# Attention and FFN on eight cores: two halves for five FC1 units, four low parts on VectorE, a new order of the work

## The chip, the cores and the metric

One Trainium2 chip, all 8 cores. Each core computes one batch row of 1024 tokens and talks to no other. The metric is the device time of the slowest core in microseconds. TensorE is PE, its weight load PEld, VectorE DVE, ScalarE ACT, GpSimd POOL, SyncE SP.

## The reference

For each batch row, x is (1024, 512), with a context of the same shape. The first layer is an mLSTM with 8 heads: the layer norm of x is the query, the context is key and value.

```python
x = x + mlstm(layernorm(x), ctx, ctx, gates, ln_scale)
h = layernorm(x) * ln_gamma + ln_beta
y = silu(h @ w1 + fc1_bias)            # w1 = (fc1_q - 128) * scales[group of 128 rows], 512 x 2048
x = x + 0.5 * (y @ w2 + fc2_bias)      # w2 = (fc2_q - 128) * scales, 2048 x 512
```

In the mLSTM, the gates of all tokens are matmuls, the forget gate is summed along the sequence and a running maximum is taken; scores are weighted by the exponential of gate sums, and each head's sum is divided by a normaliser. The result is layer-normed and scaled.

## The kernel before

**Tiling.** The 1024 tokens are 8 chunks of 128 (`c`), in pairs (`n`) of 256. The mLSTM is worked out chunk by chunk with a carried `state`; gates go by pairs. FC1 is done for a pair of chunks and 256 of the 2048 hidden columns at a time: that is a unit `u`, 8 units for each pair, 32 in all. Both FFN matmuls run on fp32r in high and low parts: `h` is split into `hhi` and `hlo`, W2 into `w2h` and `w2l`, `y` into `yhi` and `ylo`.

**A unit.** FC1 has four parts `k`, one for each 128 rows of W1, because the scales change with the group. Part k is four matmuls (two column tiles, high and low) into `ypsum[k % 2]` (tile `YY`, two banks). Part 0 is taken out by ACT, with bias and scale, into `ybuf`; parts 1, 2 and 3 by DVE (`add_part`, L644), which multiplies by the scale and adds to `ybuf` in place, two instructions each. Then ACT takes tanh, DVE forms `yfull` (L674), ACT copies the high part `yhi` (L507), POOL subtracts for `ylo` (L405), and PE does FC2 in four quarters `q`, three matmuls each, into `ZZ`.

**What sets the order.** There is no scheduler at run time. Each engine walks through the same count of ticks `t`, and at each tick issues in program order what is due then; semaphores do the rest, and an engine's queue is in order. A unit begins every `UNIT` = 16 ticks, FC1 part k at tick 16u + 4k, FC2 quarter q at 16u + 38 + 4q; `FFN` gives the tick of the other steps within a unit. Steps of chunks 2 to 7 stand at `END[c] + STAGE[step][c % 2]`, gate steps at `END[2n] + GATE[step]`, those of chunks 0 and 1 at `START_AT`. FC1 begins at tick 0; all before it is the first pair's mLSTM and the loading of weights. `W1_AT` and `W2` place the conversions of the weights: `w1` from int32 by ACT (8 pieces, L588); for W2, in 16 pieces, PE broadcasts the scales (`bc`), DVE scales (`raw`, L908), ACT takes the high part (`hi`), POOL the low (`lo`). `WARM` gives numbers of extra matmuls on PE ahead of a step, whose results nobody reads. `KEYS_AHEAD` and `VALUES_AHEAD` place the later loads in SP's queue.

**What FC1 waits for.** The first FC1 waits for `hhi` and `hlo` of chunks 0 and 1. The chain to them for a chunk c is: `weigh` (DVE, scores times exponentials), `h` (PE), `hout`, `norm`, `h_stats`, `hs`, `x1`, `o_stats` (DVE), `o_rstd` (POOL), `coef` (DVE), `hn` (ACT), `hT` (PE), `hfull` and `hhi` (ACT), `hlo` (`low_part`, L291, DVE for chunks 0 and 1, POOL for the others). `upd`, `state` and `inter` carry the state from chunk to chunk; `fac` evacuates gate factors that `score` 1 waits for, since both use the tile `SC`.

**How PE is bound to the others.** Part 2 of a unit waits till ACT has read part 0, part 3 till DVE has read part 1, part 0 of the next unit till part 2 is read, and so on (L929).

## Time and profile before

| | before |
|---|---|
| median of 3 runs | 300.45 us (300.43 to 301.94) |
| profiled execution | 301.35 us |
| its span, slowest core | 299.4 us |
| cores' spans | 296.1 to 299.4 us |
| PE busy | 267.6 us, 89% |
| DVE busy | 213.9 us, 71% |
| ACT busy | 152.9 us, 51% |
| POOL busy | 131.3 us, 44% |

The profile is of the slowest core of one execution. Busy shares are means over the span; what an engine's idle time costs is seen only by who waits for whom. The line number L655 is `add_part`'s instruction, L949 FC1's matmul, L973 FC2's. The granted clock of 1.00 is TensorE at its higher level, 0.5 at its lower; a value between is a mix over the stretch.

### The profile page before, as it was taken

What the parts mean: (1) busy time and instruction counts of PE and PEld (TensorE: products, weight loads), DVE (VectorE), ACT (ScalarE), POOL (GpSimd) and SP (SyncE); (2) the same over time, 40 slices, a digit from 0 to 9 for tenths busy, and PEclk for the clock granted to TensorE, in tenths of its full rate; (3) what the DMA queues carried; (4) which work ended last, traced back from release to release, by engine and by line L of the source; (5) the groups of instructions that cost most, each with busy time, mean ns of one, the idle gap of its engine ahead of it and who ended that gap; (6) DMA issues with size and microseconds to landing.
All of it is one profiled execution on the core that took longest, in us unless ns stands there. A gap on an engine that the chain in (4) does not pass through costs nothing.

```text
span 299.4 us, 4759 instructions; the slowest of 8 cores (296.1 to 299.4 us)
## 1 busy us (share of the span) xinstructions
PE 267.6 (89%) x1656; PEld 217.2 (73%) x1656; DVE 213.9 (71%) x513; ACT 152.9 (51%) x271; POOL 131.3 (44%) x147
## 2 busy tenths in 40 slices
PE   2798997666999996699999997799999999999994
PEld 2566684454888874488888876688788888888883
DVE  1538589778867889853696968975987966775751
ACT  1444855937554449273257449443435575544340
POOL 5330214630898981255375541280744542313321
PEclk9999997975599999758999999799999999999999
DMA  5899995000003010000004100000010000010001
GB/s 155 215 288 285 303 327 167 12 0 1 2 0 107 0 35 0 1 2 0 2 35 143 36 2 0 0 0 2 1 72 0 2 0 0 2 71 1 2 0 70
DMA packets 16797, 17.55 MB, mean 59 GB/s; under 512 B 2420, under 2 KB 12660, under 8 KB 16774
## 3 DMA queue, kind: packets, MB, share of 16 engines
q1 hardware_dynamic: 16486, 16.95, 18.9%
q10 hardware_dynamic: 288, 0.31, 0.4%
q8 instruction: 13, 0.21, 0.3%
q14 instruction: 10, 0.08, 0.1%
HBM read 15.16 MB, written 2.10 MB: 58 GB/s over the span
## 4 chain that ended last, share of the span: by engine, by line
PE 68%; DVE 16%; issue 5%; ACT 4%; DVEq 3%; DMA 2%; POOL 1%; POOLq 0%
PE ZZ L973 25%; PE YY L949 19%; PE SA L1131 4%; PE SC L1054 4%; DVE ybuf L655 3%; PE SC L1082 3%; PE SC L1109 3%; DMA xr<-x 2%; DVE g_r L693 2%; PE SC L1120 2%; PE YY L927 1%; PE SA L1092 1%; PE SA L1036 1%; PE SA L1140 1%; PE SA L1095 1%
## 5 line engine op out<-in xcount | busy, mean ns | idle before, releaser
L655 DVE SCALAR_TENSOR_TENSOR ybuf<-YY,ccol,ybuf 128x256 f32<-128x256 f32 x192 | 83.5, 476 | 38.0 <-PE YY L949 26.8
L949 PE MATMUL YY<-hhi,w 128*128 128x256 f32 x256 | 73.7, 308 | 14.5 <-DVE ybuf L655 11.5
L405 POOL TENSOR_TENSOR ylo<-yfull,yhi 128x512 fp32r<-128x512 f32 x32 | 44.2, 1381 | 74.8 <-ACT yhi L507 74.7
L949 PEld LDWEIGHTS YY<-hhi,w 128*128 128x128 f32 x256 | 51.4, 201 | 26.9 <-DVE ybuf L655 17.3
L949 PE MATMUL YY<-hlo,w 128*128 128x256 f32 x256 | 69.7, 293 | 0.0
L949 PEld LDWEIGHTS YY<-hlo,w 128*128 128x128 f32 x256 | 51.7, 202 | 4.0
L973 PE MATMUL ZZ<-w2h,yhi 128*128 128x512 f32 x128 | 53.4, 417 | 0.6 <-POOL ylo L405 0.6
L973 PE MATMUL ZZ<-w2l,yhi 128*128 128x512 f32 x128 | 51.9, 406 | 0.0
L973 PE MATMUL ZZ<-w2h,ylo 128*128 128x512 f32 x128 | 51.9, 405 | 0.0
L492 ACT ACTIVATE ybuf<-YY,ccol 128x256 f32<-128x256 f32 x64 | 32.7, 565 | 35.9 <-PE YY L949 35.9
L507 ACT ACTIVATE yhi<-yfull 128x512 fp32r<-128x512 f32 x32 | 20.1, 628 | 31.3 <-DVE yfull L674 31.3
L973 PEld LDWEIGHTS ZZ<-w2h,ylo 128*128 128x128 f32 x128 | 25.2, 197 | 6.0
L973 PEld LDWEIGHTS ZZ<-w2h,yhi 128*128 128x128 f32 x128 | 25.0, 195 | 2.5 <-issue 1.4
L674 DVE SCALAR_TENSOR_TENSOR yfull<-ytanh,ybuf 128x512 f32<-128x512 f32 x32 | 25.1, 783 | 1.4 <-ACT ytanh L501 1.4
L973 PEld LDWEIGHTS ZZ<-w2l,yhi 128*128 128x128 f32 x128 | 25.1, 196 | 0.8
L501 ACT ACTIVATE ytanh<-ybuf 128x512 f32<-128x512 f32 x32 | 20.2, 632 | 5.5 <-PE ZZ L973 4.4
L472 POOL TENSOR_TENSOR w2l<-w_raw,w2h 128x512 fp32r<-128x512 f32 x16 | 21.2, 1333 | 1.8 <-ACT w2h L593 1.8
L927 PE MATMUL SC<-maskneg,identr 128*128 128x512 f32 x43 | 14.1, 477 | 5.6 <-DVE identr L627 5.6
L295 POOL TENSOR_TENSOR hlo<-hfull,hhi 128x512 fp32r<-128x512 f32 x6 | 8.4, 1395 | 20.4 <-ACT hhi L583 20.4
L1131 PEld LDWEIGHTS SA<-vaug,dmat 128*128 128x128 f32 x128 | 15.3, 192 | 0.5
L1131 PE MATMUL SA<-vaug,dmat 128*128 128x65 f32 x128 | 15.4, 273 | 0.0
L574 ACT ACTIVATE hfull<-SA,ccol 128x128 f32<-128x128 f32 x32 | 12.0, 458 | 6.4 <-PE SA L1140 6.3
(144 smaller groups left out, 414.6 us busy)
## 6 DMA issues: line engine op xcount, KB each, us to landing
w_raw<-q SPq DMA_DIRECT2D x16, 512.0 KB, 11.0
kT<-ctxT SPq DMA_DIRECT2D x4, 512.0 KB, 6.9
vaug<-ctx SPq DMA_DIRECT2D x8, 256.0 KB, 3.9
out<-xr SPq DMA_DIRECT2D x8, 256.0 KB, 2.1
xr<-x SPq DMA_DIRECT2D x7, 256.0 KB, 10.2
staged<-gate_wT SPq DMA_DIRECT2D x1, 384.0 KB
xr<-x ACTq DMA_DIRECT2D x1, 256.0 KB, 6.4
ccol<-cols ACTq DMA_DIRECT2D x1, 44.0 KB, 6.8
```

The lines of the kernel that those rows point to most:

```text
L405: pool.tensor_tensor(ylo[:, u % YD, :], yfull[:, u % YD, :], yhi[:, u % YD, :].bitcast(F32), ALU.subtract).then_inc(s_["ylo_ready"], 1)
L472: pool.tensor_tensor(w2l[:, j, :], w2_raw[:, j, :], w2h[:, j, :].bitcast(F32), ALU.subtract).then_inc(s_["w_lo"], 1)
L492: last = act.activation(ybuf[:, u % 2, js], ypsum[0][:, js], ACT.Identity, bias=b1c[:, j:j + 1], scale=s1c[:, j:j + 1])
L501: act.activation(ytanh[:, u % YD, :], ybuf[:, u % 2, :], ACT.Tanh, scale=0.5).then_inc(s_["pre_ready"], 1)
L507: act.activation(yhi[:, u % YD, :], yfull[:, u % YD, :], ACT.Copy).then_inc(s_["yhi_ready"], 1)
L574: last = act.activation(hfull[:, n % 2, k, c % PAIR * P:(c % PAIR + 1) * P], SA[:, 0, k * P:(k + 1) * P], ACT.Identity, bias=bcol[:, k:k + 1],
L655: last = dve.scalar_tensor_tensor(out=acc, in0=ypsum[k % 2][:, js], scalar=s1c[:, k * NJ + j:k * NJ + j + 1], in1=acc, op0=ALU.mult, op1=A ...
L674: dve.scalar_tensor_tensor(out=yfull[:, u % YD, :], in0=ytanh[:, u % YD, :], scalar=1.0, in1=ybuf[:, u % 2, :], op0=ALU.add, op1=ALU.mult) ...
L927: pe.matmul(bank, identr[:, :], maskneg[:, :].unsqueeze(1).broadcast_to([P, PR, P]), start=True, stop=True)
L949: last = pe.matmul(ypsum[k % 2][:, js], w1[:, k, j * P:(j + 1) * P], ht[:, n % 2, k, :], start=ht is hhi, stop=ht is hlo)
L973: last = pe.matmul(zpsum[m][:, :], yt[:, u % YD, ms], wt[:, j, :], start=False, stop=j == NJ - 1 and i == 2)
L1131: last = pe.matmul(SA[:, e, pr * VW:(pr + 1) * VW], dmat[:, c % 2, e, pr, :], vaug[:, c % VV, pr, e * VW:(e + 1) * VW], start=True, stop=True)
```

## The change

**Halves.** In the five units 20, 23, 25, 27 and 29 the sum is formed in two halves. ACT takes part 2 out as well, with scale only, into a new tile `vhalf` (`part2a`). DVE adds part 3 to `vhalf` and no longer part 2 to `ybuf`. POOL adds `vhalf` to `ybuf` (`vadd`), and tanh waits for that. These units have ticks of their own (`FFN_H`). The semaphore counts of parts follow (`act_parts`, `dve_parts`).

**Low parts.** In the units 3, 23, 29 and 31 DVE subtracts for `ylo`, at tick 37 of the unit, and POOL doesn't.

**Order.** `START_AT`, `STAGE`, `GATE`, `FFN`, `WARM` and the weight steps have new ticks, mostly by one to ten. `y` stands at tick 24 instead of 25, part 2 on DVE at 12 instead of 13. `w1` conversions are spread from tick -70 to -35 (before: -86 to -72), which puts the last three behind `G_act` 1, the last two behind `hn` 0. `hn` 1 is put behind `hhi` 0 and one `w2h`, `hlo` 1 on DVE before `state` 1, `raw` 7 and `raw` 8. SP issues its first loads in another order. Loads of later keys and values move in SP's queue. 61 warming matmuls instead of 67.

**Space.** The row of gate biases lies in a staging tile, `epsrow` is half as wide and broadcast.

```diff
-END = [None, None, 102, 125, 185, 232, 313, 361]
+END = [None, None, 102, 125, 185, 233, 313, 360]
...
-    ("gmax", 0): -130, ("x_rstd", 3): -130, ("T", 3): -130, ("arg", 0): -128, ("T_act", 2): -124, ("side_a", 0): -124,
-    ("T_act", 3): -112, ("ln_bc", 0): -110, ("exps", 0): -108, ("side_b", 0): -108, ("side_c", 0): -108,
-    ("rside", 0): -108, ("exp", 0): -102, ("arg", 1): -102, ("ET", 0): -102, ("lin", 0): -100, ("ln_sb", 0): -98,
-    ("rside", 1): -98, ("exp", 1): -92, ("fl", 0): -92, ("kg", 0): -92, ("weigh", 0): -88, ("fac", 0): -88,
-    ("score", 1): -88, ("weigh", 1): -86, ("state", 0): -84, ("hout", 0): -82, ("upd", 0): -80, ("kg", 1): -80,
-    ("h", 0): -78, ("norm", 0): -78, ("hint", 1): -74, ("inter", 1): -72, ("h_stats", 0): -68, ("h", 1): -66,
-    ("hs", 0): -64, ("G_act", 1): -62, ("hout", 1): -60, ("G", 1): -58, ("h_rstd", 0): -58, ("x1", 0): -54,
-    ("norm", 1): -50, ("o_rstd", 0): -50, ("hn", 0): -48, ("o_stats", 0): -46, ("h_stats", 1): -44, ("coef", 0): -42,
-    ("hs", 1): -40, ("hfull", 0): -36, ("x1", 1): -30, ("o_stats", 1): -30, ("h_rstd", 1): -28, ("upd", 1): -28,
-    ("hn", 1): -24, ("hT", 0): -22, ("o_rstd", 1): -20, ("hhi", 0): -16, ("coef", 1): -14, ("hlo", 0): -12,
-    ("hT", 1): -12, ("state", 1): -10, ("hfull", 1): -8, ("decay", 1): -6, ("hhi", 1): -4, ("hlo", 1): 4,
-    ("r", 0): 16, ("r", 1): 36,
...
+    ("side_c", 0): -104, ("exp", 0): -104, ("rside", 0): -102, ("arg", 1): -102, ("ET", 0): -102, ("lin", 0): -100,
+    ("ln_bc", 0): -98, ("rside", 1): -92, ("fl", 0): -92, ("weigh", 0): -90, ("score", 1): -88, ("fac", 0): -86,
+    ("weigh", 1): -86, ("exp", 1): -84, ("state", 0): -84, ("hout", 0): -82, ("kg", 0): -80, ("norm", 0): -78,
+    ("ln_sb", 0): -76, ("hint", 1): -76, ("h", 0): -74, ("upd", 0): -68, ("h_stats", 0): -68, ("inter", 1): -64,
+    ("kg", 1): -64, ("hs", 0): -60, ("h_rstd", 0): -56, ("h", 1): -54, ("hout", 1): -54, ("G", 1): -52,
+    ("x1", 0): -52, ("G_act", 1): -46, ("norm", 1): -46, ("o_stats", 0): -46, ("h_stats", 1): -42, ("hn", 0): -42,
+    ("coef", 0): -40, ("hs", 1): -38, ("o_rstd", 0): -38, ("x1", 1): -36, ("h_rstd", 1): -34, ("hfull", 0): -30,
+    ("upd", 1): -28, ("o_stats", 1): -26, ("o_rstd", 1): -26, ("hT", 0): -24, ("hhi", 0): -18, ("decay", 1): -14,
+    ("hn", 1): -12, ("coef", 1): -12, ("hT", 1): -10, ("hlo", 0): -8, ("hfull", 1): -6, ("hhi", 1): -6,
+    ("hlo", 1): -6, ("state", 1): -4, ("r", 0): 12, ("r", 1): 54,
...
 FFN = {
-    "part0": 0, "part1": 8, "part2": 13, "part3": 15, "tanh": 17, "y": 25, "yhi": 25, "ylo": 23,
-    "fc2": 38, "z": 41,
+    "part0": 0, "part1": 8, "part2": 12, "part3": 15, "tanh": 17, "y": 24, "yhi": 25, "ylo": 23, "fc2": 38, "z": 41,
+    "low": 37,
 }
-W1_AT, W1_STEP = -86, 2
-W2 = {"bc": -41, "raw": -36, "hi": -16, "lo": 2}
+W1_AT, W1_STEP = -70, 5
+W2 = {"bc": -41, "raw": -38, "hi": -14, "lo": 3}
...
 WARM = {
-    ("T", 0): 8, ("T", 1): 5, ("T", 2): 17, ("arg", 0): 2, ("arg", 1): 5, ("h", 0): 1, ("upd", 0): 4, ("h", 1): 4,
-    ("hT", 0): 2, ("hT", 1): 13, ("score", 0): 6,
+    ("T", 0): 11, ("T", 1): 4, ("T", 2): 7, ("arg", 0): 2, ("arg", 1): 5, ("upd", 0): 2, ("h", 1): 5, ("hT", 0): 5,
+    ("hT", 1): 11, ("score", 0): 9,
 }
-KEYS_AHEAD, VALUES_AHEAD = -52, 10
+HALVES = [20, 23, 25, 27, 29]
+LOW_DVE = [3, 23, 29, 31]
+FFN_H = {
+    "part2a": 9, "vadd": 9, "part3": 16, "tanh": 19, "y": 26, "yhi": 27, "ylo": 26,
+}
+KEYS_AHEAD, VALUES_AHEAD = -34, 14
...
+                u = unit_due("vadd", t)
+                if u >= 0:
+                    if more(pool, "part_dve", dve_parts(u, 3)):
+                        pool.wait_ge(s_["part_dve"], dve_parts(u, 3))
+                    pool.tensor_tensor(ybuf[:, u % 2, :], ybuf[:, u % 2, :], vhalf[:, :], ALU.add).then_inc(s_["v_ready"], 1)
                 u = unit_due("ylo", t)
-                if u >= 0:
+                if u >= 0 and u not in LOW_DVE:
...
+                u = unit_due("part2a", t)
+                if u >= 0:
+                    if more(act, "fc1_part", 4 * u + 3):
+                        act.wait_ge(s_["fc1_part"], 4 * u + 3)
+                    if more(act, "v_ready", halves_before(u)):
+                        act.wait_ge(s_["v_ready"], halves_before(u))
+                    for jj in range(JU):
+                        j, js = u % UB * JU + jj, slice(jj * R, (jj + 1) * R)
+                        last = act.activation(vhalf[:, js], ypsum[0][:, js], ACT.Copy, scale=s1c[:, 2 * NJ + j:2 * NJ + j + 1])
+                    last.then_inc(s_["part_act"], 1)
...
                     j, js = u % UB * JU + jj, slice(jj * R, (jj + 1) * R)
-                    acc = ybuf[:, u % 2, js]
+                    acc = vhalf[:, js] if half else ybuf[:, u % 2, js]
...
+                u = unit_due("low", t)
+                if u in LOW_DVE:
+                    if more(dve, "yhi_ready", u + 1):
+                        dve.wait_ge(s_["yhi_ready"], u + 1)
+                    dve.tensor_tensor(ylo[:, u % YD, :], yfull[:, u % YD, :], yhi[:, u % YD, :].bitcast(F32),
+                                      ALU.subtract).then_inc(s_["ylo_dve"], 1)
```

SP's first loads, in order, before: `x` 2, `x` 3, `w1` 0 to 3, `k` 1, `v` 1, `w1` 4, `w2` 0, `w1` 5, 6, `x` 4, `w1` 7, `x` 5, `w2` 1, `x` 6, `w2` 2 to 4, `x` 7, `w2` 5 to 7. After: `w1` 0, `x` 2, `x` 3, `w2` 0, `v` 1, `w1` 1, 2, `x` 4, `w2` 1, `k` 1, `w2` 2, `w1` 3, `w2` 3, `x` 5, `w1` 4 to 6, `x` 6, `w1` 7, `w2` 4 to 6, `x` 7, `w2` 7.

## Rows read from the trace of the kernel before

**Rows 1.** Windows: busy us and count of each engine, granted clock, DMA share, GB/s.
```profile
60.30:82.00 21.70, 16.66 (x76) 13.50 (x77) 17.70 (x44) 12.35 (x22) 8.14 (x7) 0.62 0.00 1
...
112.00:130.00 18.00, 12.74 (x60) 9.45 (x58) 14.59 (x39) 11.42 (x21) 6.25 (x5) 0.82 0.00 1
...
180.00:195.00 15.00, 11.52 (x59) 9.42 (x58) 13.57 (x33) 10.26 (x21) 3.27 (x3) 0.89 0.00 0
...
195.00:288.00 93.00, 92.82 (x608) 79.49 (x607) 68.79 (x158) 46.18 (x85) 37.39 (x31) 1.00 0.03 12
```

**Rows 2.** Waits of PE, whole span: total us, times, longest.
```profile
PE YY L949 <- DVE ybuf L655: 11.5, 8, 2.2
```

**Rows 3.** Waits of PE between 195 and 288 us.
```profile
PE YY L949 <- ACT ybuf L492: 0.2, 1, 0.2
```

**Rows 4.** Cores: span and mean granted clock.
```profile
core 3: 299.4 us, clock 0.937
...
core 5: 296.1 us, clock 0.954
```

**Rows 5.** Timeline of PE: first FC1 matmul of units 0, 20 and 30.
```profile
60.30 0.35 PE L949 MATMUL YY<-hhi,w 128*128 128x256 f32 x1 [2.44 <-DVE hlo L295]
...
230.88 0.39 PE L949 MATMUL YY<-hhi,w 128*128 128x256 f32 x1
...
279.34 0.28 PE L949 MATMUL YY<-hhi,w 128*128 128x256 f32 x1
```

**Rows 6.** Timeline of PE ahead of FC1: `h` 0, a warming block, `hT` 1.
```profile
36.17 1.89 PE L1131 MATMUL SA<-vaug,dmat 128*128 128x65 f32 x16
...
52.59 3.15 PE L927 MATMUL YY<-maskneg,identr 128*128 128x512 f32 x13
...
55.58 0.60 PE L1140 MATMUL SA<-ident,hn 128*128 128x128 f32 x4
```

**Rows 7.** Timeline of DVE: `hout` 0, two `raw`, `hlo` 0, `state` 1, `hlo` 1, part 1.
```profile
38.10 0.17 DVE L801 TENSOR_TENSOR nrms<-SA,hint 128x8 f32<-128x8 f32 x1 [1.73 <-PE SA L1131]
...
47.66 1.27 DVE L908 SCALAR_TENSOR_TENSOR w_raw<-w_raw,ZZ 128x512 f32<-128x512 int32 x2
...
55.09 0.69 DVE L295 TENSOR_TENSOR hlo<-hfull,hhi 128x512 fp32r<-128x512 f32 x1 [0.72 <-ACT hhi L583]
...
56.29 0.42 DVE L791 TENSOR_TENSOR state<-state,SC 128x260 f32<-128x260 f32 x1
...
58.79 1.37 DVE L295 TENSOR_TENSOR hlo<-hfull,hhi 128x512 fp32r<-128x512 f32 x1 [0.88 <-ACT hhi L583]
...
62.19 0.88 DVE L655 SCALAR_TENSOR_TENSOR ybuf<-YY,ccol,ybuf 128x256 f32<-128x256 f32 x2 [1.43 <-ACT ybuf L492]
```

**Rows 8.** Timeline of ACT: six `w1` conversions, `hn` 0, `hfull` 0, `hn` 1.
```profile
35.58 5.78 ACT L588 ACTIVATE w<-w_raw 128x1024 fp32r<-128x1024 int32 x6
...
48.68 0.80 ACT L552 ACTIVATE hn<-hx,ocoefs,orstds 128x512 f32<-128x512 f32 x1
...
52.32 1.51 ACT L574 ACTIVATE hfull<-SA,ccol 128x128 f32<-128x128 f32 x4 [2.84 <-PE SA L1140]
...
53.71 0.82 ACT L552 ACTIVATE hn<-hx,ocoefs,orstds 128x512 f32<-128x512 f32 x1
```

**Rows 9.** Timeline at the end: y's low part of unit 31, and FC2 behind it.
```profile
291.68 1.28 POOL L405 TENSOR_TENSOR ylo<-yfull,yhi 128x512 fp32r<-128x512 f32 x1 [2.36 <-ACT yhi L507]
...
293.11 0.47 PE L973 MATMUL ZZ<-w2h,yhi 128*128 128x512 f32 x1 [0.62 <-POOL ylo L405]
```

**Rows 10.** Line L674 on DVE: min/median/max ns, first and last start.
```profile
L674 DVE SCALAR_TENSOR_TENSOR yfull<-ytanh,ybuf x32: 677/681/1704, 74.8 to 290.2; 128x512 f32<-128x512 f32 x32
```

**Rows 11.** Line L463 on POOL: min/median/max ns, first and last start.
```profile
L463 POOL TENSOR_TENSOR kg<-vaug,fac x7: 1047/1049/1057, 32.1 to 197.4; 128x512 f32<-128x512 f32 x7
```

**Rows 12.** The page's groups: part 0 on ACT (busy us, mean ns).
```profile
L492 ACT ACTIVATE ybuf<-YY,ccol 128x256 f32<-128x256 f32 x64 | 32.7, 565 | 35.9 <-PE YY L949 35.9
```

**Rows 13.** The page's GB/s moved in 40 equal slices of the span.
```profile
GB/s 155 215 288 285 303 327 167 12 0 1 2 0 107 0 35 0 1 2 0 2 35 143 36 2 0 0 0 2 1 72 0 2 0 0 2 71 1 2 0 70
```

More of the change, by code:

```diff
@@ L50 @@
-    "h_stats": (-39, -40), "hs": (-34, -36), "o_rstd": (-24, -33), "x1": (-28, -27), "o_stats": (-22, -24),
-    "coef": (-17, -15), "hn": (-20, -17), "hT": (-10, -11), "hfull": (-10, -12), "hhi": (-4, -8), "hlo": (-13, -10),
-    "r": (13, 23),
+    "x_stats": (-198, -193), "x_rstd": (-191, -197), "q_norm": (-177, -187), "T_act": (-149, -173), "T": (-161, -174),
+    "rside": (-74, -73), "decay": (-66, -66), "inter": (-68, -67), "kg": (-66, -68), "hint": (-64, -63),
+    "arg": (-64, -61), "exp": (-61, -63), "score": (-64, -60), "weigh": (-60, -57), "upd": (-50, -53),
@@ L53 @@
+    "state": (-45, -48), "h": (-56, -50), "hout": (-47, -47), "norm": (-56, -53), "h_rstd": (-39, -39),
+    "h_stats": (-42, -41), "hs": (-37, -36), "o_rstd": (-23, -29), "x1": (-24, -26), "o_stats": (-21, -24),
+    "coef": (-17, -15), "hn": (-18, -17), "hT": (-10, -11), "hfull": (-11, -11), "hhi": (-2, -6), "hlo": (-15, -8),
+    "r": (24, 23),
 }
 GATE = {
-    "G": -102, "G_act": -104, "cum": -92, "gmax": -91, "side_a": -91, "side_b": -85, "side_c": -83, "lin": -79,
-    "exps": -83, "fl": -76, "fac": -71, "ET": -71,
+    "G": -102, "G_act": -104, "cum": -92, "gmax": -92, "side_a": -92, "side_b": -85, "side_c": -83, "lin": -79,
@@ L961, in fc2 @@
                         pe.wait_ge(s_["yhi_ready"], u + 1)
-                    if more(pe, "ylo_ready", u + 1):
-                        pe.wait_ge(s_["ylo_ready"], u + 1)
+                    low = sum(v in LOW_DVE for v in range(u + 1))
+                    if u in LOW_DVE:
+                        pe.wait_ge(s_["ylo_dve"], low)
+                    elif more(pe, "ylo_ready", u + 1 - low):
+                        pe.wait_ge(s_["ylo_ready"], u + 1 - low)
                 if j == 0:
```

95 lines of the change are left out of this document (56 added, 39 removed).

## The prediction

> **What bounds the kernel now.** I read the busy time and the granted clock by stretch first [rows 1], then who keeps TensorE (PE) waiting [rows 2, 3], then the cores side by side [rows 4], then the timeline of each engine at the places that came out of this [rows 5 to 9]. In the 93 us from 195 to 288, PE is busy 92.82 us at clock 1.00 [rows 1] and waits 0.2 us for ScalarE (ACT) [rows 3]: there PE alone is the bound. PE is not the bound in three stretches. From 60.3 to 82 it is busy 16.66 of 21.7 us at clock 0.62, from 112 to 130 12.74 of 18 us at 0.82, from 180 to 195 11.52 of 15 us at 0.89. In each of them VectorE (DVE) is 81% to 90% busy [rows 1], and over the span PE waits 11.5 us, eight times, for DVE's `add_part` [rows 2]. These are the stretches in which gates of a pair are worked out on DVE between parts of FC1. Before 60.3 us there is no FC1 at all: it starts when DVE's `hlo` of chunk 1 has landed [rows 5, 7]. So time can be won in four places: the start of FC1, the three DVE stretches, the clock behind them, and the end.
>
> **The base.** The profiled execution took 301.35 us for a span of 299.4; the median of the runs is 300.45, 0.9 less. I sum against 301.35 and carry the sum over to 300.45. The time is that of the slowest core, and cores differ by 3.3 us: core 3 takes 299.4 at mean clock 0.937, core 5 296.1 at 0.954 [rows 4].
>
> **Halves.** Each of units 20, 23, 25, 27, 29 takes two `scalar_tensor_tensor` off DVE (0.88 us the pair, [rows 7]), gives ACT two reads of PSUM (2 x 565 ns = 1.13 us by part 0's row) [rows 12] and GpSimd (POOL) one 128x512 add. The add has no row; the nearest are `kg`, same shape, f32 out, 1.05 us [rows 11], and the y low part, 1.28 us [rows 9]. I take 1.05. The five units lie between 230.88 and 279.34 us [rows 5], where PE is the bound: 5 x 0.88 = 4.4 us of DVE time bring nothing except the 0.2 us of idle [rows 3], so 0 to -0.2, taken -0.1. What must not come late is the chain to FC2. The add waits for part 3 on DVE; it puts 1.05 us ahead of tanh and takes the 0.88 us of part 2 out of the chain. y, its high part and its low part follow. POOL's `ylo` of the unit before stands ahead of the add (tick 7 against 9), and ACT's part 2 stands ahead of the high part of the unit before, which delays that by at most 1.13 us. POOL is only 37.39 of 93 us busy there [rows 1], and FC2 of a unit starts 38 ticks after its FC1: ten units take 48.46 us [rows 5], 4.85 us for 16 ticks, so 11.5 us. If that cover is gone, a late unit costs up to 1.1 us, five of them 5.5: I keep up to +1 in the range.
>
> **y's low part by DVE.** Of the units 3, 23, 29 and 31, the last one is on the path: POOL's `ylo` runs from 291.68 to 292.96, PE resumes at 293.11 [rows 9]. DVE is idle there. The same subtraction on DVE takes 0.69 us undisturbed (`hlo`, 128x512, fp32r out, [rows 7]) against 1.28, so PE resumes at 292.5: -0.6; PE had been idle since about 292.3, so no more than 0.8 is to be had. Bounds -0.8 to -0.5, taken -0.6. Units 23 and 29 lie in the stretch in which PE is full: 0. Unit 3 puts 0.69 us on DVE just ahead of the coefficients of chunk 2, at about 111 us (an estimate by its tick), and takes 1.28 us off POOL. DVE enters its full stretch at 112, so the bounds are 0 to +0.7; the 1.28 us off POOL, which is busy nearly all of 80 to 110, speak for the lower end: taken +0.1.
>
> **The start of FC1, followed.** (a) DVE now does `weigh` 0 before `fac`, and `score` 1 on PE waits for `fac`; that puts `score` 1 about 0.5 us later (an estimate). But `h` 0 no longer stands behind four warming matmuls and `upd` 0: it starts at about 34.3 rather than 36.17 [rows 6]. `upd` 0 follows behind two warming matmuls (37.1), and DVE's `state` 0 stands ahead of `hout` 0, so `hout` 0 starts at 37.6 rather than 38.10 [rows 7]: -0.5. (b) Until 48.85 DVE runs without a gap, so that holds. `x1` of chunk 1 passes one `raw` (0.64 us a piece, [rows 7]), `o_stats` 1 gets two ahead of it, and ends at 50.8, as before. (c) On ACT `w1` conversion 5 (0.96 us each [rows 8]) now stands ahead of `hn` 0, and 6 and 7 ahead of `hfull` 0: `hn` 0 49.65 rather than 48.68. `hT` 0 on PE was late anyway (it waited behind `bc` 2, `upd` 1, `bc` 3), `hfull` 0 starts at 52.35: nothing changes against 52.32 [rows 8]. (d) `hn` 1 now follows `hhi` 0 and a `w2h`, at 54.85 rather than 53.71. `hT` 1 used to wait for 13 warming matmuls till 55.58 [rows 6], though `hn` 1 had ended at 54.5; now it waits for `hn` 1 and 11 of them, 55.95: +0.4. (e) `hhi` 1 follows `hfull` 1 directly, without the `w2h` between them (-0.5), and DVE's `hlo` 1 stands ahead of `state` 1. In the kernel before, `hlo` 1 took 1.37 us, with a POOL subtraction beside it, where its twin took 0.69 [rows 7]; now POOL has no high part of W2 ready then. FC1 starts at 59.5 rather than 60.30: -0.8. With `hlo` disturbed again it is -0.1. Bounds: -1.6 (the warming block ends early) to +1.3 (next part).
>
> At (e) the trace and a rule meet. `yfull` on DVE, with two inputs in SBUF, takes 0.68 us at the median and 1.70 at worst [rows 10]. By the Trainium skill (SBUF — State Buffer, Who interferes with whom) a DVE instruction with two SBUF inputs and a GpSimd instruction that reads SBUF exclude each other, one with at most one SBUF input isn't touched. That speaks against this change: it trades `add_part` from PSUM, which isn't touched, for POOL adds that can block `yfull`. By the rule the price is at most 1.05 us for each add.
>
> **From there to 82 us.** At the start of FC1 DVE has `state` 1 and `raw` 7 still to do, 0.42 + 0.64 = 1.1 us more than before [rows 7]. But it then waited 1.43 us for ACT [rows 7], and this work and `raw` 9 fit in there. `raw` 12 moves ahead of `lin` 1 and so 0.64 ahead of part 1 of unit 1, which PE waits for; a later `raw` is done already when its turn would come. Bounds -0.7 to +0.7, taken 0. The stretches at 112 and 180 keep their order but for a tick here and there: PE's waits there stay. DMA: `k`, `v` 1, `x` 4 and `W2` move ahead of most of `W1`. The last `W1` piece comes behind about 9.7 MB rather than 7.6, at 39 us rather than 32 by the rate of the page [rows 13], and is needed at about 51: hidden.
>
> **Sum.** -0.8 (start) + 0 (to 82) + 0.1 (unit 3) - 0.1 (halves) - 0.6 (end) - 0.2 (slightly earlier DVE work in the stretches, between 0 and the 0.5 us that `y` one tick earlier could bring) = -1.6. 301.35 - 1.6 = 299.75 for an execution like the profiled one, and 300.45 - 1.6 = 298.85, said as 298.9, for the median.
>
> **Rivals.**
> 1. *Forecast*, 298.9, own range 297.3 to 300.3: 0.45.
> 2. *The clock comes with it.* On core 5 the clock is higher and the span 3.3 us shorter with the same program [rows 4]. If the earlier start leaves fewer gaps ahead of FC1 on all cores, the slow ones go the way of core 5: 298.9 - 3.3 = 295.6. For it: 0.62 and 0.82 in the DVE stretches [rows 1]. Against: the gaps inside these stretches stay. 0.13.
> 3. *The change doesn't do what it says*: DVE time is freed where it isn't wanted, the start gains nothing, and only the end is left. 300.45 - 0.6 = 299.9; bounds 299 to 301. 0.19.
> 4. *Slower, by the start.* In the kernel after, `hlo` 1 stands in DVE's queue ahead of `state` 1, `raw` 7, 8 and 9, so whatever delays `hn` 1 delays all of it. Three conversions (2.9 us) stand in the path of chunk 0, where (c) gave them a cover of 2.2 us (49.48, end of `hn` 0, to 51.63). If `hT` 0 is ready at 50.4 but G's evacuation on ACT ends later than I put it, `hfull` 0, `hhi` 0 and `hn` 1 each move out by the same. With 1.3 us at the start of FC1, 1.0 of DVE work behind it that then isn't covered, and 0.5 of lower clock: 300.45 + 2.8 - 0.6 = 302.6. It decides once `hn` 1 starts after 56.2, 1.3 later than in (d). 0.16.
> 5. *The shared port.* By the row of `yfull`, 1.0 us at worst for each of five adds, part of it on the path only if PE then waits: 300.45 + 1.5 = 302.0. 0.07.
>
> **Chances and range.** About 0.5% is what a measurement of this kernel can tell from no change, so faster is under 298.95 and slower over 301.95. Faster: 0.29 of case 1, all of case 2 (0.13), 0.03 of case 3, together 0.45. Same: 0.16 of case 1, 0.15 of case 3, 0.02 of case 4, together 0.33. Slower: 0.14 of case 4, all of case 5 (0.07), 0.01 of case 3, together 0.22. Range: from case 2 to case 4, 295.5 to 302.4.
>
> **What will show it.** Start of FC1: first L949 matmul at 59.5 (case 4: after 61). Unit 3: DVE subtraction near 111 us, no PE wait of its own. Halves: PE waits in the last 90 us stay under 0.5 us. The end: PE resumes 0.6 us earlier relative to the last FC1 matmul. Clock from 60 to 82: 0.6 again (case 2: 0.7 or more). I am wrong if PE's waits for `add_part` at 112 or 180 change by more than 1 us, since I found nothing that moves them.

## The result: the typical core gets faster, the slowest one slower

The kernel after takes 302.04 us (median of 16 runs, 301.33 to 302.46), the kernel before 300.85 in the same series: ratio 1.0032, 95% interval 1.0019 to 1.0045. That is 1.2 us slower where 1.6 faster was forecast, and within 0.5% of no change. The profiled execution of after took 301.89 us for a span of 299.7 on its slowest core, core 1. Executions in which one die ran at a lower clock and longer throughout are left out of every time and ratio here.

The views that answer to [rows 1, 2, 3], for the profiled core of after. First windows, columns as in [rows 1]:

```profile
59.10:82.00 22.90, 16.34 (x77) 13.16 (x78) 19.55 (x46) 12.86 (x23) 9.13 (x7) 0.69 0.00 1
112.00:130.00 18.00, 11.74 (x60) 8.87 (x59) 16.05 (x43) 11.84 (x23) 6.64 (x8) 0.89 0.01 1
180.00:195.00 15.00, 12.24 (x60) 9.36 (x58) 11.96 (x30) 9.67 (x19) 2.56 (x2) 0.89 0.00 0
195.00:288.00 93.00, 92.18 (x606) 79.99 (x607) 66.33 (x153) 50.80 (x96) 40.66 (x34) 1.00 0.03 12
```

Then PE's waits over the whole span (total us, times, longest):

```profile
PE YY L997 <- DVE ybuf L695: 14.4, 9, 2.8
```

From 195 us on little has changed: PE is full but for 0.8 us. PE's waits for `add_part` have grown from 11.5 to 14.4 us, by 1.4 of it between 60 and 82 us (4.6 to 6.0) and by 1.0 between 108 and 130. In the 93 us DVE has 2.46 us less to do, ACT 4.62 and POOL 3.27 more; a wait of 0.6 us for `add_part` and one of 0.3 for `hn` are new there.

None of this tells why the time rose. Two views do. The first is the list of cores; before had its cores from 296.1 to 299.4 [rows 4]:

```profile
core 0: 295.2 us, clock 0.952
core 1: 299.7 us, clock 0.937
...
core 4: 299.6 us, clock 0.937
...
core 7: 295.3 us, clock 0.952
```

Four cores are at 295.2 to 295.7, below every core of before, and two are over 4 us longer. Over all runs (16 of after, 29 of before in the next series) the median core of a run fell from 297.6 to 296.6 us, and the slowest core of a run rose from 298.6 to 299.9. The slow ones are not the same cores each time: in this execution 1 and 4, in the next run 1, 3, 5, 6 and 7.

The second view is the granted clock behind the DVE stretch, core 1 and then core 7 of after (columns as above):

```profile
118.00:122.00 4.00, 2.08 (x14) 1.81 (x14) 3.83 (x12) 3.12 (x5) 0.77 (x1) 1.00 0.01 2
122.00:126.00 4.00, 2.06 (x10) 1.14 (x8) 3.47 (x12) 0.00 (x0) 1.25 (x2) 0.98 0.00 0
126.00:130.00 4.00, 2.55 (x8) 1.80 (x9) 3.03 (x10) 3.05 (x6) 2.31 (x2) 0.50 0.00 0
130.00:134.00 4.00, 4.00 (x29) 3.69 (x30) 1.74 (x5) 2.77 (x6) 0.87 (x2) 0.50 0.00 0
134.00:138.00 4.00, 4.00 (x15) 3.23 (x15) 1.60 (x4) 0.63 (x1) 4.00 (x4) 0.50 0.00 0
```

```profile
118.00:122.00 4.00, 2.60 (x12) 2.37 (x13) 3.71 (x14) 2.49 (x4) 1.35 (x2) 0.78 0.01 2
122.00:126.00 4.00, 2.83 (x11) 1.54 (x10) 3.48 (x10) 0.22 (x1) 0.66 (x1) 0.80 0.00 0
126.00:130.00 4.00, 3.17 (x14) 2.33 (x15) 2.71 (x10) 3.46 (x7) 2.93 (x2) 0.63 0.00 0
130.00:134.00 4.00, 4.00 (x34) 3.57 (x34) 2.61 (x7) 2.66 (x6) 1.18 (x2) 0.94 0.00 0
134.00:138.00 4.00, 4.00 (x33) 3.25 (x32) 2.63 (x5) 1.73 (x2) 3.89 (x6) 1.00 0.00 0
```

On both cores PE is idle for 1.2 to 1.9 of the 4 us up to 126. On core 1 the clock then is 0.50, the lower of its two levels (1.2 GHz), for 12 us, in eight of which PE is full; on core 7 it is back at 1.00 by 134. Core 7 had its low clock earlier, 0.78 and 0.80 from 118 to 126, where PE waits for DVE in any case: units 4 to 6 take 30.3 us on both cores. Core 1 was at 1.00 and 0.98 there and has the low clock where PE is the bound. What decides which of the two a core gets, the runs don't show.

To tell such stretches from the rest I take, on each core of a profiled execution, the starts of the first FC1 multiplication of units in PE's timeline, and their differences. The last row ends with PE's last multiplication, about 3 us before the end of the span. Median of the 8 cores in us, with the ends in brackets where cores differ:

| stretch | before | after | order alone + filling (e14) | before + filling (e13) | after + filling (e9) |
|---|---|---|---|---|---|
| start of FC1 | 58.4 (57.7-60.3) | 59.6 (58.7-60.0) | 59.1 (59.0-60.1) | 58.3 (58.0-60.3) | 59.2 (58.4-59.7) |
| units 0 to 3 | 36.6 (36.0-37.3) | 36.8 (36.6-38.1) | 38.0 (36.7-38.1) | 37.0 (36.0-37.4) | 37.9 (36.7-38.1) |
| units 4 to 6 | 30.7 | 30.3 | 31.1 | 30.7 | 30.4 |
| unit 7 | 13.7 (11.2-13.8) | 11.5 (10.7-14.6) | 9.2 | 9.2 | 9.2 |
| units 8 to 12 | 34.0 | 34.4 | 34.4 | 34.0 | 34.4 |
| units 13 to 19 | 56.1 | 55.8 | 55.9 | 56.2 | 55.9 |
| units 20 to 23 | 20.2 | 19.7 | 20.3 | 20.2 | 19.7 |
| units 24 to 30 | 32.9 | 33.0 | 32.9 | 32.9 | 33.0 |
| unit 31 to PE's end | 12.2 | 11.6 | 12.2 | 12.2 | 11.6 |

From unit 8 on all cores of a kernel agree within 0.3 us, and after is 1.1 us shorter there than before. What sets cores apart is the start, units 0 to 3 and unit 7, and a core that draws 14.6 in unit 7 is the one that is timed.

### The profile page after: what moved, and what is told of

Same layout as the page of the kernel before. It is cut to its first block, busy times and chain, and to the rows that moved or that the text cites. A ratio compares the mean times of both kernels' runs of the same rounds, so it can differ in the third digit from the quotient of the medians.

```text
span 299.7 us, 4754 instructions; the slowest of 8 cores (295.2 to 299.7 us)
## 1 busy us (share of the span) xinstructions
PE 264.1 (88%) x1650; PEld 215.4 (72%) x1650; DVE 211.2 (70%) x507; ACT 157.9 (53%) x281; POOL 131.3 (44%) x148
## 4 chain that ended last, share of the span: by engine, by line
PE 63%; DVE 19%; issue 5%; DVEq 4%; POOL 4%; ACT 4%; POOLq 0%; ACTq 0%
PE ZZ L1024 24%; PE YY L997 16%; DVE ybuf L695 4%; PE SA L1182 4%; PE SC L1160 3%; PE SC L1133 3%; PE SC L1105 2%; PE YY L973 2%; DVE g_r L739 2%; PE SC L973 2%; PE SC L1171 1%; DVE w_raw L954 1%; PE SA L1146 1%; PE SA L1143 1%; PE SA L1191 1%
## 5 line engine op out<-in xcount | busy, mean ns | idle before, releaser
L695 DVE SCALAR_TENSOR_TENSOR ybuf<-YY,ccol,ybuf 128x256 f32<-128x256 f32 x172 | 74.9, 477 | 33.5 <-PE YY L997 23.7
L997 PE MATMUL YY<-hhi,w 128*128 128x256 f32 x256 | 72.7, 304 | 17.4 <-DVE ybuf L695 14.4
L432 POOL TENSOR_TENSOR ylo<-yfull,yhi 128x512 fp32r<-128x512 f32 x28 | 36.3, 1296 | 69.2 <-ACT yhi L546 69.2
L1024 PE MATMUL ZZ<-w2l,yhi 128*128 128x512 f32 x128 | 51.1, 399 | 0.0
L1024 PEld LDWEIGHTS ZZ<-w2h,ylo 128*128 128x128 f32 x128 | 24.6, 192 | 5.8
L540 ACT ACTIVATE ytanh<-ybuf 128x512 f32<-128x512 f32 x32 | 20.2, 632 | 7.3 <-PE ZZ L1024 4.3
L714 DVE SCALAR_TENSOR_TENSOR yfull<-ytanh,ybuf 128x512 f32<-128x512 f32 x32 | 22.3, 696 | 2.4 <-ACT ytanh L540 2.4
L973 PE MATMUL SC<-maskneg,identr 128*128 128x512 f32 x38 | 12.2, 467 | 5.5 <-DVE identr L666 5.5
L310 POOL TENSOR_TENSOR hx<-hx,nrms 128x512 f32<-128x512 f32 x6 | 6.8, 1130 | 21.0 <-DVE nrms L865 21.0
## 6 DMA issues: line engine op xcount, KB each, us to landing
w_raw<-q SPq DMA_DIRECT2D x16, 512.0 KB, 11.5
xr<-x SPq DMA_DIRECT2D x7, 256.0 KB, 10.7
```

Source lines behind the costliest of these rows:

```text
L432: pool.tensor_tensor(ylo[:, u % YD, :], yfull[:, u % YD, :], yhi[:, u % YD, :].bitcast(F32), ALU.subtract).then_inc(s_["ylo_ready"], 1)
L540: act.activation(ytanh[:, u % YD, :], ybuf[:, u % 2, :], ACT.Tanh, scale=0.5).then_inc(s_["pre_ready"], 1)
L695: last = dve.scalar_tensor_tensor(out=acc, in0=ypsum[k % 2][:, js], scalar=s1c[:, k * NJ + j:k * NJ + j + 1], in1=acc, op0=ALU.mult, op1=A ...
L714: dve.scalar_tensor_tensor(out=yfull[:, u % YD, :], in0=ytanh[:, u % YD, :], scalar=1.0, in1=ybuf[:, u % 2, :], op0=ALU.add, op1=ALU.mult) ...
L973: pe.matmul(bank, identr[:, :], maskneg[:, :].unsqueeze(1).broadcast_to([P, PR, P]), start=True, stop=True)
L997: last = pe.matmul(ypsum[k % 2][:, js], w1[:, k, j * P:(j + 1) * P], ht[:, n % 2, k, :], start=ht is hhi, stop=ht is hlo)
```

## Experiments

Eighteen kernels ran. "Old order" is START_AT, STAGE, GATE, END, FFN, W1, W2, WARM, KEYS_AHEAD and SP's loads of the kernel before, in the code of the kernel after. Each time is a median; each ratio compares the means of the runs with those of the kernel before in the same series, so where the runs fall into two groups the two differ.

### Parts of the change

**e1_order_only**, the new order with neither halves nor low parts on DVE:

```diff
-HALVES = [20, 23, 25, 27, 29]
-LOW_DVE = [3, 23, 29, 31]
+HALVES = []
+LOW_DVE = []
```


> The new order alone: no halves, all low parts by POOL again. Theory A (the order costs, the halves and the low parts gain): the last stretch from the first FC1 matmul of unit 31 to the end is 12.1 us again, unit 20 to 24 takes 20.2 again, so 1.2 us slower than the changed kernel, about 303.2 us, and FC1 starts at 59 to 60 us. Theory B (the halves or the low parts cost through the shared port or a longer chain, the order is harmless): 300 to 301 us.

302.38 us, 1.0052 (1.0034 to 1.007). A's stretches came as said (20.3 us for units 20 to 23, 12.2 from unit 31 to PE's end), its time didn't: 302.4 and not 303.2. **e2_old_order**, the reverse: both lists as in the change, all tables and loads as before.

```diff
-END = [None, None, 102, 125, 185, 233, 313, 360]
+END = [None, None, 102, 125, 185, 232, 313, 361]
...
-KEYS_AHEAD, VALUES_AHEAD = -34, 14
+KEYS_AHEAD, VALUES_AHEAD = -52, 10
```


> The order of the kernel before, with the five halves and the four low parts by VectorE of the change. Theory A: 300.85 - 1.2 = 299.6 us, FC1 starts at 57.7 to 58.6 on most cores. Theory B: at or above 302 us.

303.66 us, 1.0089 (1.0064 to 1.0113): dearer than either kernel. **e3_old_low_only** is e2 without the halves:

```diff
-HALVES = [20, 23, 25, 27, 29]
+HALVES = []
```


> The order of the kernel before, no halves, low parts of units 3, 23, 29 and 31 by VectorE. The last FC1 unit to the end shrinks by 0.6 us and nothing else moves: 300.2 us. If unit 3 costs its 0.69 us in VectorE's full stretch, 300.9. The difference to the old order with halves is what the halves are worth: 0.1 by my prediction, 0.6 by the stretch from unit 20 to 24 of the changed kernel.

300.63 us, 0.9982 (0.9964 to 1.0001). The four low parts alone make nearly no time, although seven cores of e3's profile have spans of 292.9 to 295.8 us: the eighth (298.2) took 14.5 for unit 7. Over its twelve executions the median core is 3.5 us below that of before (294.1 against 297.6), the slowest 0.1. By time the halves cost 3.0 us in the old order; the segments show 1.2 of it (units 20 to 23: 21.4 against 20.2). The rest I can't place: e2's profiled execution took 301.6 us, 2.1 below its median. **e4_new_start** takes START_AT, WARM, W1, W2 and SP's loads from the change and nothing else:

```diff
-    ("hn", 1): -24, ("hT", 0): -22, ("o_rstd", 1): -20, ("hhi", 0): -16, ("coef", 1): -14, ("hlo", 0): -12,
+    ("upd", 1): -28, ("o_stats", 1): -26, ("o_rstd", 1): -26, ("hT", 0): -24, ("hhi", 0): -18, ("decay", 1): -14,
...
-W1_AT, W1_STEP = -86, 2
+W1_AT, W1_STEP = -70, 5
```

> Only the ticks of chunks 0 and 1, the warming matmuls, the weight steps and the first loads are new; no halves, no low parts by VectorE, the order of chunks 2 to 7 is that of before. Theory C (the loss is at the start): FC1 starts 1.1 us later on the median core, 302 us or more. Theory D (the loss comes after, from the new place of steps of chunks 2 to 7): FC1 start late all the same but the stretches behind it as before, so 301 or less once the slow cores catch up.

300.99 us, 1.002 (1.0005 to 1.0035). That is D's time, and not by D's account: FC1 starts at 59.1 (58.2 to 60.0), units 0 to 3 take 38.0 instead of 36.6, and unit 7, near which nothing was moved, takes 9.3 to 11.1 us instead of 11.2 to 13.8 and hides most of the loss. So a change at the start also shifts what is drawn at unit 7. **e8_new_loads** has of this only the loads and conversions:

```diff
-W1_AT, W1_STEP = -86, 2
-W2 = {"bc": -41, "raw": -36, "hi": -16, "lo": 2}
+W1_AT, W1_STEP = -70, 5
+W2 = {"bc": -41, "raw": -38, "hi": -14, "lo": 3}
```


> The kernel before with only SP's order of the loads and the places of the conversions of the weights (W1_AT, W1_STEP, W2) as in the change; the places of the start and the warming multiplications are the old ones. FC1 started at a median of 58.3 us in before and 59.1 in e4_new_start, which has both. Theory A, the later loads and conversions cost the time: FC1 starts at 59.0 to 59.5, the time is 301 to 301.8. Theory B, it is the new places of the start: FC1 starts at 58.0 to 58.5, the time is 300.3 to 301.

302.57 us, 1.0055 (1.0036 to 1.0074). FC1 starts at 60.14 (59.2 to 60.8) where before has 58.39, and it and the time are later than A said: the new loads and late conversions cost 1.8 us of the start, and the new places win 1.1 of them back. It is the conversions' place and not the landing of the loads: on core 3 ACT runs three conversions (2.93 us) ahead of `hn` 0 and two behind it without idle time, `hT` 0 waits 1.91 us for `hn` 0, and `hfull` 0 follows the conversions at once.

### Why halves cost in the old order

The timelines of POOL, ACT, DVE and PE of core 5 of e2, from unit 20's addition on (start, us, engine and line, what it does, in brackets the wait before it):

```profile
237.64 1.29 POOL L427 TENSOR_TENSOR ybuf<-ybuf,vhalf 128x512 f32<-128x512 f32 x1
```
```profile
238.97 0.64 ACT L541 ACTIVATE ytanh<-ybuf 128x512 f32<-128x512 f32 x1 [2.07 <-POOL ybuf L427]
240.57 0.81 ACT L592 ACTIVATE hn<-hx,ocoefs,orstds 128x512 f32<-128x512 f32 x1 [0.96 <-DVE ocoefs L944]
```
```profile
239.64 0.69 DVE L715 SCALAR_TENSOR_TENSOR yfull<-ytanh,ybuf 128x512 f32<-128x512 f32 x1 [1.73 <-ACT ytanh L541]
240.25 0.15 DVE L943 TENSOR_SCALAR ocoefs<-orstds 128x1 f32<-128x1 f32 x1
```
```profile
241.53 0.30 PE L1192 MATMUL SA<-ident,hn 128*128 128x128 f32 x1 [1.51 <-ACT hn L592]
```

The addition holds tanh for 2.07 us, `yfull` holds DVE's queue for 1.73, and `coef` of chunk 7, ready long before, stands behind it at the same tick, 346. So `hn` and `hT` are late and PE waits 1.51 us where it is otherwise full. **e7_coef_earlier** moves that one step:

```diff
 START_AT = {
+    ("coef", 7): 345,
```


> Old order with all five halves and four low parts (as e2_old_order, 303.7), with one step moved by one place: coef of chunk 7 stands at tick 345, ahead of yfull of unit 20 on VectorE, instead of at 346 behind it. Theory A, the halves cost 1.2 us in the old order because VectorE waits for the later tanh of unit 20 with coef, and so hn and hT of chunk 7, queued behind it: units 20 to 23 take 19.6 to 20.2 us instead of 21.4, and the time falls by 1.2 to 1.8, to 302.2 (301.5 to 302.8). Theory B, the halves are dear by themselves (two conversions by ACT and an addition by POOL of 1.29 us): 21.4 stays and the time is 303.5 to 304.

301.35 us, 1.0014 (0.9989 to 1.0039), 2.3 below e2; units 20 to 23 take 20.4 instead of 21.4. On DVE `coef` now runs from 238.17 on, ahead of `yfull`, and no wait for it is left; PE waits 0.4 us for `hn`:

```profile
238.23 1.07 DVE L945 TENSOR_SCALAR ocoefs<-orstds,omvs 128x2 f32<-128x2 f32 x1
239.98 0.69 DVE L716 SCALAR_TENSOR_TENSOR yfull<-ytanh,ybuf 128x512 f32<-128x512 f32 x1 [0.68 <-ACT ytanh L542]
```

A's account holds; the 20.4 is 0.2 above its range, and 0.2 above the 20.2 without halves. The change itself has `coef` 7 at 345; this is the room that its new order makes.

### The clock, with the waits filled

The waits of PE for `add_part` are filled with multiplications nobody reads, into a half of SA that is free there:

```diff
+                if t in FILL:
+                    sa_free(t, "T")
+                    for _ in range(FILL[t]):
+                        pe.matmul(SA[:, 1, :], identr[:, :],
+                                  maskneg[:, :].unsqueeze(1).broadcast_to([P, PR, P]), start=True, stop=True)
                 u, k = divmod(t, UNIT)
```

**e5_fill_low** is e3, **e6_fill_after** is the change, both with

```diff
+FILL = {100: 8, 108: 7, 112: 9}
```

> Old order with the four low parts on VectorE (as e3_old_low_only), plus 24 multiplications without a reader (512 columns, into SA's second half) on TensorE in its three waits for add_part between about 116 and 127 us: 8 ahead of FC1 unit 6 part 1, 7 ahead of part 3, 9 ahead of unit 7 part 0. Theory A, the slowest core is slow by its clock after that stretch (from unit 7's start to unit 8's: 10.7 us on six cores of e3_old_low_only, 12.3 and 14.5 on the others): with TensorE kept busy the clock doesn't fall, all eight cores take 10.7 or less, the spans of the cores come within 1 us of each other and the time is 296 to 298.5. If they also avoid the low clock that all cores still show at 124 to 130, 295 or less. Theory B, the long unit 7 is made by waits and not by the clock: the filling only delays FC1 by what of it outlasts a wait, 0 to 1 us, and the time is 300.6 to 301.6, with the cores as far apart as before.

> The changed kernel with the same 24 filling multiplications at the same places. Theory A: all cores take 10.7 us or less from unit 7 to unit 8 (14.5 on the two slowest of the changed kernel), so the time falls by about 3.8 from 302.0, to 297.5 to 299. Theory B: no fall, 302 to 303.

299.56 us, 0.9907 (0.987 to 0.9944), and 300.32, 0.995 (0.9918 to 0.9982). Unit 7 takes 9.2 us on all sixteen cores, less than the 10.7 of after's best. But the time missed A's numbers, since the same chance turned up at the next gate stretch: on two cores of e5 and three of e6, unit 15 takes 13.4 us instead of 8.9. The single executions show it too: three of e6's twelve took 296.6 to 296.9 us and nine 300.1 to 300.5, with nothing between. **e9_fill_both** fills that stretch too.

```diff
-FILL = {100: 8, 108: 7, 112: 9}
+FILL = {100: 8, 108: 7, 112: 9, 228: 8, 236: 2, 240: 9}
```

> The changed kernel with the 24 filling multiplications of e6_fill_after and 19 more in the waits of the next gate stretch (8 ahead of FC1 unit 14 part 1, 2 ahead of part 3, 9 ahead of unit 15 part 0). In e6_fill_after all cores took 9.3 us for unit 7, but three of eight then took 13.4 for unit 15 against 8.9 on the others. Theory A, each such stretch leaves the clock to chance and the slowest core sets the time: unit 15 takes 8.9 or less on all cores, the cores end within 1.5 us of each other, and the time falls from 300.3 to 296.5 (296 to 297.5). Theory B, the clock is low for another reason (it comes a fixed time after the first filling, or the power of the cores together asks for it): some cores still show a stretch of 4 us at the low clock, at unit 15 or later, and the time is 299.5 to 301.

296.93 us, 0.9866 (0.9853 to 0.9879); all cores from 293.7 to 294.9. Core 0 at that stretch, in e6 and then in e9:

```profile
186.00:190.00 4.00, 1.93 (x11) 1.45 (x11) 3.62 (x11) 1.21 (x3) 0.48 (x2) 0.93 0.00 0
190.00:194.00 4.00, 4.00 (x22) 2.94 (x20) 0.94 (x4) 1.65 (x3) 2.71 (x2) 0.50 0.00 0
```
```profile
186.00:190.00 4.00, 4.00 (x22) 3.40 (x21) 3.66 (x10) 0.81 (x3) 0.96 (x1) 1.00 0.00 0
190.00:194.00 4.00, 4.00 (x37) 3.21 (x35) 2.42 (x9) 1.95 (x4) 3.14 (x2) 1.00 0.02 4
```

Only work without a reader was added, so PE had more to do and not less, and 5.1 us went. The low clock in these two stretches comes from PE's waits; theory B (power, or a fixed time behind the first filling) falls. By the Trainium skill (TensorE: Matmul & The Clock Gate, HAM oscillation — how this bites in real kernels) waits that bring the low rate back are paid for each time they recur; the trace agrees in part: unit 7 takes 10.7 to 14.6 us against 9.2 and, once its waits are filled, unit 15 up to 13.4 against 8.9, but not every core pays at each, and not the same.

### The change without the chance

**e13_fill_before** and **e14_fill_order** have e9's filling in the kernel before and in the new order alone.

> The kernel before with the 43 filling multiplications of e9_fill_both, nothing else of the change. Its slowest cores lose 4.4 us of their unit 7 (13.6 to 9.2) and keep the rest. Theory A, the change's own terms are a gain once no core is slow by its clock: this comes out 0.5 to 1.5 us above e9_fill_both (296.9), at 297.4 to 298.5. Theory B, the terms cancel (start and units 0 to 3 1.5 dearer, unit 3's low part, halves and the tail 2.3 cheaper, the rest even): within 0.4 of 296.9.

> The new order alone, without halves and low parts on VectorE, with the same 43 filling multiplications. By the segments of the cores without a low clock, the low part of unit 3 is worth 1.0, the halves 0.7 and the tail 0.6 in this order: 2.3 above e9_fill_both, 299.2 (298.7 to 299.7), and above e13_fill_before by 1 to 2. If halves and low parts only moved the clock's chance: 297 to 297.5.

296.38 us, 0.9846 (0.983 to 0.9862), and 298.53, 0.9921 (0.9908 to 0.9934), 0.2 below what was expected of the order. The kernel before with filling can't be told from the change with filling (296.93; the intervals overlap): B's account, the terms cancel, at 0.1 us outside B's range. The order alone costs 2.1 us; halves and low parts bring 1.6 of that back. **e17_low_three** and **e18_halves_only** each add one part to e14:

```diff
-LOW_DVE = []
+LOW_DVE = [3]
```
```diff
-HALVES = []
+HALVES = [20, 23, 25, 27, 29]
```

> As e14_fill_order (298.5 us), with one difference: the low part of unit 3 is done by VectorE and not by GpSimd. Theory A, GpSimd's subtraction of two inputs in SBUF held up VectorE's operations with inputs in SBUF beside it: nrms of chunk 3 takes 0.15 to 0.17 us instead of 1.04, unit 6 takes 10.7 us instead of 11.5, units 7 on are unchanged, the time falls by 0.8 to 1.0 to 297.6. Theory B, the gain of 1.0 in e9_fill_both came from somewhere else in its differences: unit 6 keeps 11.5 or costs 0.1 to 0.7 more, 298.5 to 299.2.

> As e14_fill_order (298.5 us), with the five halves and no low part on VectorE. Theory A, the halves take 0.7 us out of units 20 to 23 (20.3 to 19.6), because VectorE reaches coef and so hn of chunk 7 earlier, and nothing elsewhere: 297.8. Theory B (the prediction's term): 0.1, 298.4. If it is dearer, since the vadd of unit 20 makes tanh late as in e2_old_order, over 298.8.

297.61 us, 0.9904 (0.9886 to 0.9921), and 297.92, 0.9914 (0.9895 to 0.9933): 0.9 and 0.6 below e14 by time. The kernel before was 0.5 faster in their series, so by ratio it is 0.5 and 0.2, and the intervals overlap with e14's; what carries the verdict for theory A is the segments, equal on all cores: units 4 to 6 take 30.4 instead of 31.1, units 20 to 23 19.7 instead of 20.3 (PE's wait for `hn` of chunk 7, 0.6 to 0.3 us, is the part of it that shows as a wait).

Why does taking 1.3 us off POOL and giving it to the busier DVE gain? DVE and POOL of core 7 in e14, then DVE in e17:

```profile
105.68 0.69 DVE L854 TENSOR_TENSOR hx<-SA,hint 128x512 f32<-128x512 f32 x1
106.29 1.04 DVE L858 SCALAR_TENSOR_TENSOR nrms<-nrms 128x8 f32<-128x8 f32 x1
```
```profile
106.02 1.30 POOL L433 TENSOR_TENSOR ylo<-yfull,yhi 128x512 fp32r<-128x512 f32 x1
```
```profile
105.44 0.69 DVE L854 TENSOR_TENSOR hx<-SA,hint 128x512 f32<-128x512 f32 x1
106.05 0.16 DVE L858 SCALAR_TENSOR_TENSOR nrms<-nrms 128x8 f32<-128x8 f32 x1
```

The 128x8 `nrms` (both inputs in SBUF) takes 1.04 us and ends with POOL's `ylo`, at 107.33; without it, 0.16. `hx<-SA,hint`, with one input in PSUM, takes 0.69 either way, though in e14 its last 0.35 us run beside `ylo`. This is the rule of the Trainium skill that the prediction weighed (SBUF — State Buffer, Who interferes with whom), and the trace agrees with it here, 0.9 us for one tiny instruction; only it speaks for this part of the change, not against it.

### Filling the start as well

**e12_old_start** is e9 with the start, loads and conversions of before.

```diff
-W1_AT, W1_STEP = -70, 5
-W2 = {"bc": -41, "raw": -38, "hi": -14, "lo": 3}
+W1_AT, W1_STEP = -86, 2
+W2 = {"bc": -41, "raw": -36, "hi": -16, "lo": 2}
```

> As e9_fill_both, with the start (START_AT, WARM), the loads' order and the conversions' places of the kernel before. Theory A, the new start costs 0.8 to 1.0 us: FC1 starts at 58 to 58.7 instead of 59 to 60, and the time is 0.8 to 1.2 below e9_fill_both. Theory B, only the order of the loads and conversions is dear and the new places pay for it, or the later units take up what the start gives: the time is that of e9_fill_both within 0.4.

298.34 us, 0.9913 (0.9882 to 0.9944). A fails, and B too: FC1 does start earlier (58.5), but on two cores at 59.9 and 60.5, and units 0 to 3 take 38.6. My reading is that the old start and the new later places don't fit together, which no run tests; the start can't be priced by itself this way. **e10_fill_start** is e9 with more filling, **e11_fill_old** has the same filling on e7. The added multiplications go into SA's other half.

```diff
-FILL = {100: 8, 108: 7, 112: 9, 228: 8, 236: 2, 240: 9}
+FILL = {0: 8, 16: 10, 28: 8, 100: 8, 108: 7, 112: 9, 228: 8, 236: 2, 240: 9}
```

> As e9_fill_both, with 26 more ahead of FC1 units 0 and 1: 8 ahead of unit 0 part 0, 10 ahead of unit 1 part 0, 8 ahead of its part 3, where TensorE waits 2.6, 2.8 and 2.4 us and its granted clock is 0.5 to 0.8 between 61 and 85 us. Theory A, the clock stays at 1.0 there and units 0 to 3 take less than 36.6 us: 33 to 35, the time 1.5 to 3.5 below that of e9_fill_both. Theory B, that stretch is set by VectorE (its waits are for add_part): 36.6 to 37 stays, and the time is that of e9_fill_both within 0.5, or up to 1 us above it where the filling runs at the low clock and outlasts its wait.

> The old order with all halves and low parts and coef of chunk 7 one tick earlier (as e7_coef_earlier), with all 69 filling multiplications of e10_fill_start. By the terms measured without the clock's chance (start of FC1 0.8 to 1.0 earlier than in the change, units 0 to 3 0.5 shorter, units 13 to 23 0.8 to 1.1 longer) it comes out within 0.8 us of e10_fill_start, on the lower side.

297.85 us, 0.9907 (0.9888 to 0.9926), so 0.9 above e9, and 295.88, 0.9841 (0.9824 to 0.9859), 2.0 below e10 where at most 0.8 was expected. In e10 the clock held to 76 us on all cores, then fell on six, which took 12.4 to 13.9 us for unit 2; the other two took 10.8, and they alone have the 33 to 35 us that A said for units 0 to 3 (34.9 and 35.1). **e15_fill_more** and **e16_fill_more_old** fill what was left.

```diff
-FILL = {0: 8, 16: 10, 28: 8, 100: 8, 108: 7, 112: 9, 228: 8, 236: 2, 240: 9}
+FILL = {0: 8, 16: 16, 28: 15, 32: 2, 34: 3, 100: 8, 108: 7, 112: 9, 228: 8, 236: 2, 240: 9}
```

> The changed kernel with the filling of e9_fill_both and 44 ahead of ticks 0 to 34: 8 ahead of unit 0, 16 ahead of unit 1 part 0, 15 ahead of its part 3, 2 ahead of unit 2 part 0, 3 ahead of inter of chunk 2. In e10_fill_start the clock stayed at 1.0 up to 76 us on all cores; then six had 0.5 up to 85 us (unit 2 took 13.9 us) and two had none (10.8 us), and those two ended 3 us earlier. Theory A, the waits left unfilled at 66, 73 and 77 us make that chance: all cores take 10.8 to 11, and the time is 293.5 to 295. Theory B, the power of the cores or a fixed time sets it: some cores still take 13.9 and the time is 297 to 298.

> The old order with all halves and low parts and coef of chunk 7 one tick earlier, with the same filling as e15_fill_more. Unit 2 took 10.4 to 12.0 us in e11_fill_old. Theory A: 10.4 on all cores, the time 294 to 295.2, that is 0 to 1 above e15_fill_more, whose units from 13 on are shorter. Theory B: 295.9 as e11_fill_old.

296.47 us, 0.9854 (0.9834 to 0.9873), and 294.65, 0.9796 (0.9779 to 0.9813). Core 0 at unit 2, in e10 and then in e15:

```profile
80.00:84.00 4.00, 4.00 (x12) 3.16 (x12) 3.07 (x6) 0.63 (x1) 2.41 (x4) 0.50 0.00 0
```
```profile
80.00:84.00 4.00, 4.00 (x31) 3.20 (x30) 3.18 (x7) 2.06 (x3) 3.73 (x5) 1.00 0.00 0
```

A holds for the stretch (all cores of e15 take 10.8 us for unit 2, those of e16 9.5) and in e15 not for the time: FC1 starts between 58.8 and 60.5, which spreads the spans, and the timed core, 5, ends 4.7 us behind DVE's last result where the others take 2.4 to 2.7. e16 is the best version, 6.3 us below the kernel before: old order, halves, low parts, one moved step and 87 filling multiplications. With the same filling the old order is faster both times, by 2.0 us (e11, e10) and 1.8 (e16, e15), and the intervals don't overlap: of the change's parts it is the new order that costs.

## The prediction, step by step

Timed core against timed core two terms turned the sign: the stretch to 82 us, put at 0, measured +2.0 us, and the clock behind the waits at 112, for which no term stood, +0.8 in unit 7. The others came to -2.6 where -1.6 was said.

**The base.** The first failed step. I summed against core 3 of before, where FC1 starts at 60.30; on the other seven cores it starts at 57.7 to 58.6. The page shows the slowest core, which is slow by something, and a step that follows its timeline prices that something as if all cores had it.

**The start, -0.8.** Against core 3 the number came out: `hn` 1 at 54.16 (I had 54.85), `hlo` 1 undisturbed, FC1 at 59.09 (59.5). On the typical core it is +1.2, not -0.8. The step that failed is (c), "nothing changes": conversions were moved to both sides of `hn` 0, and `hT` 0 got five warming matmuls ahead of it instead of two, which (c) doesn't name. ACT of core 5 of before, then of core 1 of after:

```profile
47.00 0.80 ACT L552 ACTIVATE hn<-hx,ocoefs,orstds 128x512 f32<-128x512 f32 x1
49.20 1.51 ACT L574 ACTIVATE hfull<-SA,ccol 128x128 f32<-128x128 f32 x4 [1.40 <-PE SA L1140]
51.34 0.82 ACT L552 ACTIVATE hn<-hx,ocoefs,orstds 128x512 f32<-128x512 f32 x1 [0.63 <-DVE ocoefs L897]
```
```profile
47.36 1.04 ACT L627 ACTIVATE w<-w_raw 128x1024 fp32r<-128x1024 int32 x1
48.31 0.80 ACT L591 ACTIVATE hn<-hx,ocoefs,orstds 128x512 f32<-128x512 f32 x1
49.02 1.99 ACT L627 ACTIVATE w<-w_raw 128x1024 fp32r<-128x1024 int32 x2
51.50 1.51 ACT L613 ACTIVATE hfull<-SA,ccol 128x128 f32<-128x128 f32 x4 [0.50 <-PE SA L1191]
...
54.16 0.82 ACT L591 ACTIVATE hn<-hx,ocoefs,orstds 128x512 f32<-128x512 f32 x1
```

On core 5 `hfull` 0 waited 1.4 us for PE, on core 3 2.84 [rows 8]. The conversions, 1.04 us before `hn` 0 and 1.99 behind it, fit into the latter cover and not into the former. But they end at 51.0 on core 1, and `hfull` 0 then still waits 0.50 us for PE. PE of core 5 of before, then of core 1 of after:

```profile
48.11 0.62 PE L927 MATMUL YY<-maskneg,identr 128*128 128x512 f32 x2
```
```profile
48.79 2.24 PE L973 MATMUL YY<-maskneg,identr 128*128 128x512 f32 x5
50.86 0.60 PE L1191 MATMUL SA<-ident,hn 128*128 128x128 f32 x4
```

`hn` 0 was ready at 49.1, and `hT` 0 came behind the warming block, at 50.86. The clock in that block was 0.52. On seven cores of after `hfull` 0 waits for PE like this, 0.5 to 0.8 us; on the eighth, core 3, the block ran at clock 1.00 in 1.33 us, `hfull` 0 follows the conversions at once, and FC1 starts first of all cores, at 58.7. So `hfull` 0 starts 2.3 us later, `hn` 1 2.8, held by the conversions and on seven cores a little longer by the warming block. e8, with the old warming, prices the moved loads and conversions by themselves: 1.8 us; no run takes the three matmuls away alone.

**To 82 us, 0.** In the sum against core 3 this is the term that missed most: +2.0. Units 0 to 3 take 0.2 us more at the median and 38.1 on the timed core, against 36.0 on core 3. Unit 2 takes 14.1 there instead of 10.8, unit 3 7.2 instead of 8.9: `arg` and `score` of chunk 2 now stand ahead of part 2 of unit 2, and run at the low clock. PE of core 1 of after:

```profile
82.29 0.63 PE L1143 MATMUL SA<-rside,lside 128*128 128x512 f32 x1
...
84.13 1.52 PE L1160 MATMUL SC<-qT,kT 64*128 64x128 f32 x16
85.58 0.39 PE L997 MATMUL YY<-hhi,w 128*128 128x256 f32 x1
```

And the same place on core 3 of before, where the FC1 part stands ahead of `arg`, and the clock is up by then:

```profile
82.62 0.28 PE L949 MATMUL YY<-hhi,w 128*128 128x256 f32 x1
...
83.09 0.39 PE L1092 MATMUL SA<-rside,lside 128*128 128x512 f32 x1
```

I had followed that order only up to 82 us. With the waits filled and the clock at 1.00 (e15) unit 2 takes 10.8 in the new order, so about 3 of the 14.1 are the low clock; on the five cores of after where the clock was up sooner it takes 12.7 to 12.9.

**Unit 3, +0.1.** Wrong sign: -0.8 by e17 (units 4 to 6, 31.13 to 30.37), -0.3 in the old order (e3 against before, 30.66 to 30.33). Its own 0.69 was mis-sized too, it took 1.25:

```profile
L723 DVE TENSOR_TENSOR ylo<-yfull,yhi x4: 681/687/1254, 110.3 to 292.6; 128x512 fp32r<-128x512 f32 x4
```

I priced what DVE gets, and not what POOL's subtraction does to DVE while it runs.

**Halves, -0.1.** In the new order -0.6 (e18), in the old one +1.2 (e2). My bound of up to 1.1 us for a late unit was near the size; what I didn't name is who stands behind it, `coef` of a chunk in DVE's queue. The addition takes 1.29 us, not 1.05, and ACT's part 0.94 for the two, not 1.13:

```profile
L530 ACT ACTIVATE vhalf<-YY,ccol x10: 467/472/476, 235.3 to 278.9; 128x256 f32<-128x256 f32 x10
```

**The end, -0.6.** Right: unit 31 to PE's end 12.15 to 11.57 (-0.6; 11.52 in e3), DVE's subtraction 0.69 for POOL's 1.28:

```profile
292.56 0.69 DVE L723 TENSOR_TENSOR ylo<-yfull,yhi 128x512 fp32r<-128x512 f32 x1 [0.70 <-ACT yhi L546]
```

**Slightly earlier work, -0.2.** Units 13 to 19 gain 0.4, units 8 to 12 lose 0.4: 0.

**What I left out.** No term stood for the clock behind the waits, and the test I named, PE's waits at 112 and 180 changing by more than 1 us, doesn't tell: at 112 they went from 4.3 to 5.3 us, on the edge of it, at 180 from 2.6 to 2.5, while cores of one execution with the same kernel differ by 3.9 us in unit 7. Timed core against timed core the terms add up like this: start -1.2 (59.1 for 60.3), units 0 to 3 +2.0, 4 to 6 -0.4, unit 7 +0.8 (14.6 for 13.7), 8 to 12 +0.4, 13 to 19 -0.4, 20 to 23 -0.5, 24 to 30 +0.1, the end -0.6, together (unrounded) +0.3, the difference of the two spans. Over all runs the slowest core lost 1.3. With units 7 and 15 filled e9 against e13 leaves +0.5, which their intervals don't tell from 0.

**The rivals.** Case 2, the clock comes with it, happened in its numbers on four cores (0.952, about 295.4 us), by unit 7 (10.7 us) and not ahead of FC1 as the case had it, and doesn't count, since a core without it is timed. Case 4 has nearly the time (302.6) but not the mechanism: `hn` 1 starts at 54.16 and 55.11, not after 56.2, `hlo` isn't late by it; its neighbour, the conversions in the path of chunk 0, is what e8 showed, and in the change the warming block on top. Case 5 did not come at `yfull`, 0.92 us at worst:

```profile
L714 DVE SCALAR_TENSOR_TENSOR yfull<-ytanh,ybuf x32: 675/682/915, 73.7 to 291.2; 128x512 f32<-128x512 f32 x32
```

## What to carry to other kernels

On eight cores the time is a maximum over cores: read a stretch on all of them before pricing a step, and take the base from the typical core as well as from the timed one. Where PE is half idle for some us, the clock falls and PE then has to run full, as here, fill its waits, in every such stretch at once, before anything else is tuned; until then a change of 1 us can't be told from the draw. Ahead of a step that is moved on an in-order queue, check each step queued behind it at the same tick; count the warming matmuls ahead of a step as part of its path; and for POOL also what DVE runs beside it.

## What was not expected

The clock's loss is not a fixed price: one program, same stretch, 10.7 us on four cores and 14.6 on two; filling gives 9.2. Filling one stretch moved the chance to the next (unit 15 was 8.8 to 8.9 on all cores until e5 and e6 filled unit 7's waits, then 13.4 on five of sixteen). Why it moved there stays open: the runs show that filling both ends it, not what carries the state from one to the other. Why one core of before starts FC1 1.7 us after the next, and two of e12 are late as well, wasn't tried either. Nor is it known why e2 by time costs more than its segments show. And DVE's 128x2 `ocoefs`, a tensor_scalar, took 1.07 us beside POOL's addition in e7, and ends with it at 239.3, where it takes 0.22 alone in e2: not only instructions with two full inputs are held up.
